# Three-part 16-bit gather tables, paired prologue banks and single one-hot operations in a four-layer graph network

## The chip, the cores and the metric

One core of one Trainium2 chip. The metric is the device time of one execution in microseconds, as the median of several runs. The kernel before was timed three times: 6723.64, 6724.72 and 6729.82 us, median 6724.72.

## The reference, cut to what matters

Two graph convolutions of two layers each over 12500 nodes of 64 features and 200000 edges, sorted by target. Layers 0 and 1 are spline convolutions: an edge's source row is multiplied by nine weight matrices, mixed by nine coefficients of the edge. Layers 2 and 3 are relational: the edge's type picks one of eight matrices. All four add a product with a root matrix and a bias.

```python
# layers 0, 1
msg = sum(B[:, k:k+1] * (x[src] @ W[k]) for k in range(9))
out = segment_sum(msg, dst, n) + x @ root + bias
# layers 2, 3
h = einsum('nd,rdf->rnf', x, W)
out = segment_sum(h[edge_type, src], dst, n) + x @ root + bias
# around them
h = maximum(layernorm(x), 0); x = x + relu(L1(relu(L0(h))))
h = maximum(layernorm(x), 0); x = x + L3(relu(L2(h)))
```

## The kernel before, in words

**Tiles and groups.** The edges lie in 1563 tiles of 128. Two small head groups hold three tiles; 390 groups of four tiles follow. Because edges are sorted by target, the targets of a group fall in a window of 40 nodes. For a group, gathered source rows (edges by 64 features) are multiplied with a one-hot matrix of edges by (matrix, node of the window), 9 x 40 or 8 x 40 columns, into the PSUM bank A (`multiply`, L799 to L802). ACT copies A to SBUF (`evacuate_A`, L531), PE multiplies it with the weights of two groups at once into Z (`project`, L804 to L812), ACT copies Z (L545), PE spreads the 40 rows of the window over 256 rows into F (`spread`, L814 to L824) and VectorE adds F to the output rows (`flush`, L1262 to L1268). Everything alternates between two buffers by the group's parity.

**Layers 0 and 1** gather each edge's row from a table in DRAM with indirect DMAs that POOL issues (L450), four for a group, into a ring of six groups. Layer 0 also sorts the edges of each group by the block of 128 nodes in which their source lies (`mark_blocks` to `keep`): the first four edges per block and group get a slot, the rest go to a spill list of two tiles per group.

**Layers 2 and 3** use that sorting. The first eight groups of a layer are done as above (plain groups: two heads and one trip of six). The other 384 groups are routed:

- `split` (VectorE L1144, ACT L509) turns the layer's input into three bf16 parts whose sum is the fp32 value, kept in SBUF as `parts`, 192 columns per block of 128 nodes.
- A *cell* is one block of nodes against a quarter (96) of the groups; there are 392 cells. For a cell SP loads its local indices to all partitions (`load_locals`, L374), VectorE makes a one-hot of them (`pick_nodes`, L1324, the operation on L1328), PE picks the rows of the block for four slots (`feed`, L861 to L872, two slots into the PSUM bank G as half 0 and two into ZY as half 1), ACT copies both halves to the buffer `y_sb` of four cells (`evacuate_Y`, L577 to L585) and issues the store to DRAM (`store_Y`, L587 to L591).
- For a routed group SP loads one row per block from that store (`load_rows`, L379), VectorE builds the one-hot of the four slots (L1453, 98 partitions by 4 x 320, bf16) and the one-hot of the two spill tiles (L1457, 128 by 2 x 320, fp32), both comparing a line of numbers in the PSUM bank C with keys; PE multiplies the slots' first two parts at full width (L1004, four products) and the third parts at half width (L1008, four), then the two spill tiles in fp32 (L1023). The spill rows come from POOL's gathers of the layer's fp32 table (L461, two for a group), into a ring of eight groups (`rows_p`); ACT writes the indices for group g + 8 behind its copy of group g (L735).

**The order of the work.** Each engine's program is written out by hand, with semaphores. In layers 2 and 3 a *prologue* feeds the first 112 cells, before any group (PE L901 to L907, ACT L626 to L631, VectorE L1369 to L1372). The main stage then has 48 trips of eight groups (`main_trip`: PE L995, ACT L719, VectorE L1448); the first 35 trips feed one cell in each group, the last 13 feed none. In the prologue ACT copies half 0, copies half 1 and issues the store of the same cell; PE's feed of the next cell waits for the copy of the same half (L865); `project` waits for the copy of half 1 because Z lies in the bank ZY. SP's queue is in order: in layer 2 it issues the stores of the table's five parts (L356, each after its part of the layer norm, `s_h`), waits for them, the root products and `split`, loads x1 back and only then runs the loads of the locals. POOL starts a layer's gathers when the table's stores have landed (L436). The plain groups use the build on L1257 (fp32, 4 x 320 columns) and the products on L801.

## Time and profile before

| | |
|---|---|
| median of three runs | 6724.72 us |
| the profiled execution | 6725.59 us |
| its span, first to last instruction | 6723.9 us |
| mean granted TensorE clock | 0.831 |
| busy: PE, VectorE, ACT, POOL | 80%, 69%, 49%, 67% |
| layer 0 | about 95 to 2035 us |
| layer 1 | about 2069 to 4004 us |
| layer 2: prologue, main stage | about 4088 to 4257 us, 4283 to 5375 us |
| layer 3: prologue, main stage | about 5418 to 5590 us, 5616 to 6710 us |

The span has four layers one after the other. PE, PEld, DVE, ACT, POOL and SP are the TensorE products, its weight loads, VectorE, ScalarE, GpSimd and SyncE; a line as L1023 is a line of the kernel. The granted clock is a share of 2.4 GHz. In a row of grouped instructions stand the line, engine, operation, output and inputs, shape and count, then the busy time and the mean of one, then the idle time of the engine before them and what ended it. An fp32 product appears as two instructions for one in the code.

### The profile page before, as it was taken

The page shows a single profiled execution, that of the slowest core. Times are in us where ns is not written, and L with a number is a line of the kernel's source. Part 1 is how long each engine was busy: PE and PEld are TensorE (multiplying, and loading weights), DVE is VectorE, ACT ScalarE, POOL GpSimd, SP SyncE. Part 2 cuts the span into 40 slices and gives each one's busy share as a digit, 9 for nine tenths or more (in the row PEclk, how much of TensorE's full clock was granted, in tenths as well). Part 3 has the DMA queues.
Part 4 walks back from the last instruction along what each step waited for, and adds up shares of the span by engine and source line. Part 5 has one row for each costly group of instructions (what it writes and reads, how often), then busy time and mean ns, then how long its engine had stood idle before and what let it go on. Part 6 is the DMA issues. An engine that isn't in the chain of part 4 may idle for free.

```text
span 6723.9 us, 192278 instructions
## 1 busy us (share of the span) xinstructions
PE 5360.0 (80%) x58014; PEld 3170.6 (47%) x58014; DVE 4667.0 (69%) x8821; ACT 3278.4 (49%) x9852; POOL 4483.9 (67%) x4738
## 2 busy tenths in 40 slices
PE   5777878787776766667666664899999958999998
PEld 3444444444444333333333333455555534555555
DVE  7777777777775444444444453698889936889898
ACT  5666666666662222222222225566665455666653
POOL 5777777777776777777777762366667623666676
PEclk9888888878887677777777765799999958999999
DMA  3111111111112111111111115566664354666643
GB/s 110 26 26 26 26 26 26 26 26 26 26 26 63 26 26 26 26 26 26 26 26 26 26 37 163 136 155 156 156 156 115 79 152 133 156 156 155 157 110 93
DMA packets 451065, 502.58 MB, mean 75 GB/s; under 512 B 119417, under 2 KB 370297, under 8 KB 450489
## 3 DMA queue, kind: packets, MB, share of 16 engines
q0 software_dynamic: 150912, 154.84, 13.9%
q1 hardware_dynamic: 212280, 231.30, 12.3%
q10 hardware_dynamic: 87808, 115.66, 5.3%
q8 instruction: 32, 0.52, 0.0%
q14 instruction: 33, 0.26, 0.0%
HBM read 366.17 MB, written 139.11 MB: 75 GB/s over the span
## 4 chain that ended last, share of the span: by engine, by line
POOL 40%; PE 28%; issue 20%; DVE 5%; DVEq 2%; ACT 2%; ACTq 1%; POOLq 1%; DMA 0%; PEldq 0%; SPq 0%
POOL rows L450 40%; PE A L1023 6%; PE A L1004 5%; PE ZY L810 4%; PE A L1008 3%; PE G L868 3%; PE F L820 3%; PE ZY L868 3%; DVEq L1263 2%; ACT wide L584 2%; DVE T L1457 1%; ACTq L590 1%; PE A L801 1%; DVE H L1267 1%; PE F L781 1%
## 5 line engine op out<-in xcount | busy, mean ns | idle before, releaser
L450 POOL DMA_INDIRECT rows<-table,index x3168 | 2992.0, 944 | 972.9 <-issue 961.4
L801 PE MATMUL A<-T,rows 128*64 128x360 f32 (+1 forms) x6336 | 1690.5, 620 | 830.8 <-DMA rows<-table,index 802.8
L461 POOL DMA_INDIRECT rows_p<-table,index_p x1536 | 1448.9, 943 | 1095.4 <-ACT index_p L735 774.2
L539 ACT ACTIVATE A_sb<-A 128x360 f32<-128x360 f32 (+1 forms) x1568 | 706.0, 450 | 1381.5 <-PE A L801 1177.1
L1253 DVE TENSOR_TENSOR T<-N,coef 128x1440 f32<-128x1440 f32 (+1 forms) x784 | 1295.9, 1653 | 81.9
L1453 DVE TENSOR_TENSOR T<-C,slots_raw 98x1280 bf16<-98x1280 f32 x768 | 1145.6, 1492 | 110.0 <-PE A L1023 108.1
L1242 DVE TENSOR_TENSOR N<-N,rel 128x160 f32<-128x160 f32 (+1 forms) x784 | 260.1, 332 | 1229.9 <-PE A L801 1216.0
L801 PEld LDWEIGHTS A<-T,rows 128*64 128x64 f32 x6336 | 410.1, 167 | 1319.0 <-DMA rows<-table,index 849.4
L810 PEld LDWEIGHTS ZY<-wide,A_sb 128*40 128x40 f32 x14112 | 730.9, 169 | 241.5 <-issue 228.1
L545 ACT ACTIVATE Z_sb<-ZY 104x64 f32<-104x64 f32 x784 | 173.4, 221 | 1164.8 <-PE ZY L810 1141.1
L810 PE MATMUL ZY<-wide,A_sb 128*40 128x64 f32 x14112 | 733.7, 286 | 0.6 <-ACT A_sb L539 0.6
L820 PEld LDWEIGHTS F<-Z_sb,R 40*128 40x128 f32 x6272 | 445.3, 200 | 503.5 <-issue 502.5
L1457 DVE TENSOR_TENSOR T<-C,spill_raw 128x640 f32<-128x640 f32 x768 | 625.2, 814 | 0.0
L1267 DVE TENSOR_TENSOR H<-F,H 128x128 f32 x1576 | 451.4, 286 | 206.3 <-DVE H L1267 177.3
L1004 PE MATMUL A<-T,wide 98*128 98x320 bf16 x3072 | 547.1, 300 | 37.0 <-issue 20.9
L1023 PE MATMUL A<-T,rows_p 128*64 128x320 f32 x3072 | 573.8, 452 | 0.0
L820 PE MATMUL F<-Z_sb,R 40*128 40x64 f32 x6272 | 553.5, 298 | 3.8 <-ACT Z_sb L545 2.5
L562 ACT ACTIVATE rows_p<-rows_p,spill_at 128x128 f32<-128x128 f32 x1536 | 486.7, 389 | 29.3 <-DVE spill_at L1295 27.2
L584 ACT ACTIVATE wide<-G 96x384 bf16<-96x384 f32 x784 | 374.9, 478 | 208.0 <-PE G L868 180.7
L555 ACT ACTIVATE R<-R_square,one 104x256 f32<-104x256 f32 x784 | 393.2, 501 | 166.2 <-ACT wide L584 166.2
L868 PE MATMUL G<-wide 128*96 (+1 forms) x1568 | 328.6, 297 | 159.7 <-ACT wide L584 84.7
L584 ACT ACTIVATE wide<-ZY 96x384 bf16<-96x384 f32 x784 | 376.8, 481 | 122.5 <-PE ZY L868 121.6
(167 smaller groups left out, 6323.1 us busy)
## 6 DMA issues: line engine op xcount, KB each, us to landing
y<-wide ACTq DMA_DIRECT2D x784, 144.0 KB
wide<-y SPq DMA_DIRECT2D x768, 147.0 KB
wide<-loc SPq DMA_DIRECT2D x784, 96.0 KB
rows<-table,index POOLq DMA_INDIRECT x3168
rows_p<-table,index_p POOLq DMA_INDIRECT x1536
table<-H SPq DMA_DIRECT2D x16, 640.0 KB, 4.0
H<-x SPq DMA_DIRECT2D x2, 3136.0 KB, 10.8
table<-x SPq DMA_DIRECT2D x4, 960.0 KB, 11.0
```

The source lines that it names most:

```text
L450: eng.indirect_dma_start(rows[:, place, t, :], None, table[l], bass.IndirectOffsetOnAxis(ap=index[:, place, t:t + 1], axis=0),).then_inc(s ...
L461: eng.indirect_dma_start(rows_p[:, place, t, :], None, table[l], bass.IndirectOffsetOnAxis(ap=index_p[:, place, t:t + 1], axis=0),).then_i ...
L539: eng.activation(at[0:height, :, :], A[par][0:height, 0:ks * WINDOW].rearrange("p (k n) -> p k n", n=WINDOW), ACT.Copy)\
L584: eng.activation(y_sb[0:SPAN, p, half * 2 * PARTSW:(half + 1) * 2 * PARTSW], Y[half][0:SPAN, 0:2 * PARTSW], ACT.Copy).then_inc(s_Y_sb[half ...
L801: return eng.matmul(A[par][half * D:(half + 1) * D, 0:LAYER_K[l] * WINDOW], rows_t, T[:, par, t, 0:LAYER_K[l] * WINDOW], start=(t < 2), st ...
L810: last = eng.matmul(Z[par * D:par * D + WINDOW, :], A_sb[:, k, par * D:par * D + WINDOW], W_sb[l][:, k, :], start=(k == 0), stop=(k == LAY ...
L820: last = eng.matmul(F[par][:, i * D:(i + 1) * D], R[par * D:par * D + WINDOW, at, i * P:(i + 1) * P], Z_sb[par * D:par * D + WINDOW, :], s ...
L868: last = eng.matmul(Y[half][0:SPAN, i * PARTSW:(i + 1) * PARTSW], pick[:, p, slot * SPAN:(slot + 1) * SPAN], parts[:, bass.ds(b, 1), :].re ...
L1004: eng.matmul(at[:, 0:REL_W], rows_y[0:BLOCKS, p, s * PARTSW:s * PARTSW + 2 * D], TB[0:BLOCKS, par, s, :], start=(s == 0), stop=False, skip ...
L1023: last = eng.matmul(at[u * D:(u + 1) * D, 0:REL_W], rows_p[:, place, u, :], TP[:, par, u, :], start=False, stop=True, skip_group_check=True)
L1253: eng.tensor_tensor(made, S[par][:, 0:tiles, :].unsqueeze(2).to_broadcast([P, tiles, ks, WINDOW]), coef[:, par, 0:tiles, :].unsqueeze(3).t ...
L1453: eng.tensor_tensor(TB[0:BLOCKS, par, :, :], line[0:BLOCKS, :].unsqueeze(1).to_broadcast([BLOCKS, SLOTS, REL_W]), slot_keys[0:BLOCKS, bass ...
```

## The change: what it does

- The tables of layers 2 and 3 hold the three bf16 parts, 192 columns, in place of 64 fp32 columns: a row has 384 bytes where it had 256. They are stored from `parts`, each part of the table after its `split` (`s_low`), and their unused rows get zeros from `slots_raw` at the kernel's start. The rings of gathered rows grow accordingly; layers 0 and 1 use their front as before.
- Gathered rows of layers 2 and 3 are multiplied in 16 bits: for a tile one full-width product (parts one and two) and one half-width product (part three) in place of one fp32 product, for the plain groups and for the two spill tiles (L1023 becomes four products). The one-hots of the plain groups and of the spill tiles become bf16.
- The slots' one-hot (L1453) and the spill one-hot (L1457) become four and two `tensor_scalar` operations of 320 columns, comparing an fp16 line in SBUF with one fp32 key per partition. The keys are scaled once at layer 2's start (`route_keys`) instead of at layer 1's start (L1321, L1322).
- In the prologue cells alternate between the bank pairs G, ZY and F0, F1. ACT copies half 0, VectorE copies half 1 behind the next cell's `pick_nodes`, and ACT issues the store of a cell behind the copy of the next one, after both copies. The feed waits for the copy of two cells before.

```diff
-        table = [nc.dram_tensor(f"table{l}", (P * P, D), FP32, kind="Internal").ap() for l in range(LAYERS)]
+        table = [nc.dram_tensor(f"table{l}", (P * P, D if l < 2 else PARTSW), FP32 if l < 2 else BF16, kind="Internal").ap()
+                 for l in range(LAYERS)]
...
+        slot_key = rel[:, 0:ROUTED * SLOTS].rearrange("p (g s) -> p g s", s=SLOTS)
+        line_h = sb("line_h", [P, REL_W], FP16)
...
-        TP = T_flat[:, SLOTS * REL_W:(SLOTS + 2 * SPILL) * REL_W].rearrange("p (a t n) -> p a t n", a=2, t=SPILL)
+        TP = T_flat[:, SLOTS * REL_W:(SLOTS + SPILL) * REL_W].bitcast(BF16).rearrange("p (a t n) -> p a t n", a=2, t=SPILL)
...
-        Y = [G, ZY]
+        Y = [[G, ZY], [F[0], F[1]]]
...
+            eng.wait_ge(s_consts, 1)
+            zeros = slots_raw[:, :, :].rearrange("p g n -> p (g n)").bitcast(BF16)[:, 0:(P - BLOCKS) // 2 * PARTSW]
+            for l in (2, 3):
+                for half in range(2):
+                    b = BLOCKS + half * (P - BLOCKS) // 2
+                    eng.dma_start(table_view(l)[:, b:b + (P - BLOCKS) // 2, :],
+                                  zeros.rearrange("p (b n) -> p b n", n=PARTSW)).then_inc(s_rest_of_table, 16)
...
+                    else:
+                        eng.wait_ge(s_low, NP * (l - 2) + i + 1)
+                        eng.dma_start(table_view(l)[:, a:b, :], parts[:, a:b, :]).then_inc(s_table, 16)
...
             def store_Y(l, cell, p):
                 r = l - 2
-                eng.wait_ge(s_Y_sb[1], cell + (r * CELLS + 2))
+                eng.wait_ge(s_Y_sb[0], cell + (r * CELLS + 3))
+                eng.wait_ge(s_Y_sb[1], cell + (r * CELLS + 3))
...
+                    def early_trip(e0, first):
                         for place in range(UNROLL):
-                            evacuate_Y(l, e0 + place, place % YRING, 0)
-                            evacuate_Y(l, e0 + place, place % YRING, 1)
-                            store_Y(l, e0 + place, place % YRING)
+                            evacuate_Y(l, e0 + place, place % YRING, 0, place % 2)
+                            if not (first and place == 0):
+                                store_Y(l, e0 + (place - 1), (place - 1) % YRING)
...
+            def multiply_parts(par, rows_t, T_t, half, first, last):
+                eng.matmul(A[par][:, 0:REL_W], rows_t[:, 0:2 * D], T_t, start=first, stop=False, skip_group_check=True)
+                return eng.matmul(A[par][half * D:(half + 1) * D, 0:REL_W], rows_t[:, 2 * D:PARTSW], T_t,
+                                  start=False, stop=last, skip_group_check=True)
...
-            def feed(l, cell, b, p, half):
+            def feed(l, cell, b, p, half, banks=0, behind=1):
                 at = cell + (l - 2) * CELLS
                 if not half:
                     eng.wait_ge(s_pick, at + 5)
-                eng.wait_ge(s_Y_sb[half], at + 1)
+                eng.wait_ge(s_Y_sb[half], at + (3 - behind))
...
                             for u in range(SPILL):
-                                last = eng.matmul(at[u * D:(u + 1) * D, 0:REL_W], rows_p[:, place, u, :],
+                                eng.matmul(at[:, 0:REL_W], rows_p[:, place, u, 0:2 * D], TP[:, par, u, :],
+                                           start=False, stop=False, skip_group_check=True)
+                            for u in range(SPILL):
+                                last = eng.matmul(at[u * D:(u + 1) * D, 0:REL_W], rows_p[:, place, u, 2 * D:PARTSW],
                                                   TP[:, par, u, :], start=False, stop=True, skip_group_check=True)
...
-                step(eng.tensor_scalar(slots_raw[:, :, :], slots_raw[:, :, :], routed[:, 0:1], None, MUL))
-                eng.tensor_scalar(spill_raw[:, :, :], spill_raw[:, :, :], routed[:, 0:1], None, MUL).then_inc(s_flags, 1)
+                eng.tensor_scalar(line_h[:, :], line_c[:, :], 1.0, None, ADD).then_inc(s_flags, 1)
...
+            def evacuate_Y(l, cell, p, banks):
+                r = l - 2
+                eng.wait_ge(s_Y[1], cell + (r * CELLS + YRING + 1))
+                eng.wait_ge(s_y_dram[p], cell * (16 // YRING) + (r * CELLS + YRING - p) * (16 // YRING))
+                eng.tensor_copy(y_sb[0:SPAN, p, 2 * PARTSW:4 * PARTSW], Y[banks][1][0:SPAN, 0:2 * PARTSW])\
+                   .then_inc(s_Y_sb[1], 1)
...
-                            eng.tensor_tensor(TB[0:BLOCKS, par, :, :],
-                                              line[0:BLOCKS, :].unsqueeze(1).to_broadcast([BLOCKS, SLOTS, REL_W]),
-                                              slot_keys[0:BLOCKS, bass.ds(at, 1), :].rearrange("p a s -> p (a s)")
-                                              .unsqueeze(2).to_broadcast([BLOCKS, SLOTS, REL_W]), ALU.is_equal)
...
+                            for slot in range(SLOTS):
+                                eng.tensor_scalar(TB[0:BLOCKS, par, slot, :], line_h[0:BLOCKS, :],
+                                                  slot_key[0:BLOCKS, bass.ds(at, 1), slot:slot + 1]
+                                                  .rearrange("p a s -> p (a s)"), None, ALU.is_equal)
+                            for u in range(SPILL):
+                                last = eng.tensor_scalar(TP[:, par, u, :], line_h[:, :],
+                                                         spill_key[:, bass.ds(at, 1), u:u + 1].rearrange("p a s -> p (a s)"),
+                                                         None, ALU.is_equal)
+                            last.then_inc(s_T, 1)
```

## Rows read from the trace of the kernel before

**Rows 1.** The page's costliest groups: xcount | busy us, mean ns | idle before

```profile
L450 POOL DMA_INDIRECT rows<-table,index x3168 | 2992.0, 944 | 972.9 <-issue 961.4
```

**Rows 2.** Stretches: length, busy PE, PEld, DVE, ACT, POOL, clock, DMA share, GB/s

```profile
4100.00:4250.00 150.00, 86.37 (x399) 53.45 (x398) 32.04 (x100) 86.30 (x200) 2.98 (x4) 0.50 0.58 165
4300.00:5100.00 800.00, 800.00 (x9724) 476.61 (x9724) 719.24 (x1081) 531.91 (x1486) 509.39 (x541) 1.00 0.64 156
5120.00:5360.00 240.00, 226.01 (x3044) 137.43 (x3040) 230.05 (x286) 99.64 (x332) 179.74 (x191) 1.00 0.36 86
```

**Rows 3.** Chain of waits by line, 4300 to 5100, then 5120 to 5360

```profile
by line: PE A L1023 23.2%; PE A L1004 18.4%; PE ZY L810 15.1%; PE A L1008 13.3%; PE G L868 10.0%; PE F L820 10.0%; PE ZY L868 10.0%
...
by line: issue 43.8%; DVE T L1457 18.9%; DVEq L1263 18.9%; DVE H L1267 6.8%; DVE T L1453 3.8%; DVEq L1267 2.4%; DVEq L1453 1.3%; DVEq L1265 0.8%; DVEq L1472 0.6%; PE A L1004 0.6%; DVEq L1452 0.6%; DVEq L1264 0.4%; PE ZY L810 0.4%; PE A L102
```

**Rows 4.** Groups of instructions, 4300 to 5100, columns as in rows 1

```profile
L1453 DVE TENSOR_TENSOR T<-C,slots_raw 98x1280 bf16<-98x1280 f32 x271 | 404.2, 1492 | 52.6 <-PE A L1023 50.9 <-issue 1.6
L1457 DVE TENSOR_TENSOR T<-C,spill_raw 128x640 f32<-128x640 f32 x270 | 219.8, 814 | 0.0
L1023 PE MATMUL A<-T,rows_p 128*64 128x320 f32 x1080 | 204.9, 458 | 0.0
L1004 PE MATMUL A<-T,wide 98*128 98x320 bf16 x1082 | 191.6, 299 | 0.0
...
L1008 PE MATMUL A<-T,wide 98*64 98x320 bf16 x1082 | 125.2, 311 | 0.0
```

**Rows 5.** Waits, 4300 to 5100: us in total, times, longest

```profile
ACT wide L584 <- PE ZY L868: 59.9, 136, 0.4
```

**Rows 6.** Timeline near 5220, POOL: start, us, what, idle before

```profile
5219.62 0.94 POOL L461 DMA_INDIRECT rows_p<-table,index_p  x1 [0.30 <-issue]
...
5220.86 0.94 POOL L461 DMA_INDIRECT rows_p<-table,index_p  x1 [0.30 <-issue]
```

**Rows 7.** Two lines after 5600: ns min/median/max, first and last start

```profile
L868 PE MATMUL ZY<-wide x560: 246/283/393, 5619.2 to 6448.1; 128*96 x181, 128*96 128x192 bf16 x6
...
L1023 PEld LDWEIGHTS A<-T,rows_p x1536: 132/136/232, 5618.0 to 6709.7; 128*64 128x64 f32 x192
```

**Rows 8.** Timeline of the prologue, one cell to the next

```profile
4151.45 0.49 ACT L584 ACTIVATE wide<-G 96x384 bf16<-96x384 f32 x1 [0.60 <-PE G L868]
...
4152.11 0.55 PE L868 MATMUL G<-wide 128*96 x2 [0.60 <-ACT wide L584]
...
4152.92 0.49 ACT L584 ACTIVATE wide<-G 96x384 bf16<-96x384 f32 x1 [0.60 <-PE G L868]
```

**Rows 9.** DMAs: two from the chain of waits, one from the issues

```profile
5436.60 5.39 DMA y<-wide
...
3998.93 3.08 DMA rows<-table,index
...
x<-H SPq DMA_DIRECT2D x4, 640.0 KB, 2.9
```

**Rows 10.** L461, 4300 to 5100 and 5120 to 5360; L1328, 4300 to 5100

```profile
L461 POOL DMA_INDIRECT rows_p<-table,index_p x541: 938/944/990, 4299.9 to 5099.7; - x181
...
L461 POOL DMA_INDIRECT rows_p<-table,index_p x191: 940/944/953, 5120.0 to 5359.5; - x191
...
L1328 DVE TENSOR_SCALAR wide<-wide,nth x270: 307/310/332, 4301.0 to 5098.0; 128x384 bf16<-128x384 f16 x135
```

**Rows 11.** Timeline of layer 2's start, POOL and DVE

```profile
4050.40 1.28 POOL L440 DMA_INDIRECT rows_head<-table,index_head  x1 [0.30 <-issue]
4050.78 1.49 DVE L1154 TENSOR_TENSOR wide<-T,wide 128x1280 bf16<-128x1280 f32 x1
...
4051.98 1.10 POOL L440 DMA_INDIRECT rows_head<-table,index_head  x1 [0.30 <-issue]
```

**Rows 12.** Groups of instructions, 4100 to 4255: one with a PSUM source

```profile
L1224 DVE TENSOR_SCALAR N<-N 128x320 f32<-128x320 f32 x1 | 0.5, 500 | 1.0 <-issue 1.0
```

More of the change, by code:

```diff
@@ L450, in _ @@
                                 eng.indirect_dma_start(
-                                    rows[:, place, t, :], None, table[l],
+                                    rows[l][:, place, t, :], None, table[l],
                                     bass.IndirectOffsetOnAxis(ap=index[:, place, t:t + 1], axis=0),
@@ L575, in keep, with evacuate_Y @@
                 last.then_inc(s_kept, 1)
-            def evacuate_Y(l, cell, p, half):
+            def evacuate_Y(l, cell, p, half, banks=0):
                 at = cell + (l - 2) * CELLS
@@ L584, in evacuate_Y @@
                 eng.activation(y_sb[0:SPAN, p, half * 2 * PARTSW:(half + 1) * 2 * PARTSW],
[L585 removed]
+                               Y[banks][half][0:SPAN, 0:2 * PARTSW], ACT.Copy).then_inc(s_Y_sb[half], 1)
             def store_Y(l, cell, p):
                 r = l - 2
[L589 removed]
+                eng.wait_ge(s_Y_sb[0], cell + (r * CELLS + 3))
+                eng.wait_ge(s_Y_sb[1], cell + (r * CELLS + 3))
                 eng.dma_start(y_dram[r].rearrange("(e j) n -> e j n", j=SPAN)[bass.ds(cell, 1), :, :]
@@ L864, in feed @@
                     eng.wait_ge(s_pick, at + 5)
-                eng.wait_ge(s_Y_sb[half], at + 1)
+                eng.wait_ge(s_Y_sb[half], at + (3 - behind))
                 for i in range(2):
                     slot = 2 * half + i
-                    last = eng.matmul(Y[half][0:SPAN, i * PARTSW:(i + 1) * PARTSW],
+                    last = eng.matmul(Y[banks][half][0:SPAN, i * PARTSW:(i + 1) * PARTSW],
                                       pick[:, p, slot * SPAN:(slot + 1) * SPAN],
@@ L913, in head @@
                     for t in range(HEADS[i]):
-                        last = multiply(l, i, HEADS[i], t, rows_head[i][:, t, :])
+                        last = multiply(l, i, HEADS[i], t, rows_head[l][i][:, t, :])
                     last.then_inc(s_A, 1)
@@ L922, in trip_of @@
                         eng.wait_ge(s_rows[place][0], w * 32 + 32)
-                        multiply(l, par, GROUP, 0, rows[:, place, 0, :])
-                        multiply(l, par, GROUP, 1, rows[:, place, 1, :])
+                        multiply(l, par, GROUP, 0, rows[l][:, place, 0, :])
+                        multiply(l, par, GROUP, 1, rows[l][:, place, 1, :])
                         if not par:
@@ L927, in trip_of @@
                         eng.wait_ge(s_rows[place][1], w * 32 + 32)
-                        multiply(l, par, GROUP, 2, rows[:, place, 2, :])
-                        multiply(l, par, GROUP, 3, rows[:, place, 3, :]).then_inc(s_A, 1)
+                        multiply(l, par, GROUP, 2, rows[l][:, place, 2, :])
+                        multiply(l, par, GROUP, 3, rows[l][:, place, 3, :]).then_inc(s_A, 1)
                         if not par:
@@ L1347, in _ @@
                     eng.wait_ge(s_flags, 1)
-                    step(eng.tensor_scalar(line, line_c[:, :], 1.0, None, ADD))
+                    settled()
+                    route_keys()
                 eng.tensor_scalar(node_w[l], node_c[:, 0:REL_W if l >= 2 else WINDOW], -float(WINDOW), None, ADD).then_inc(s_sweep, 1)
@@ L1368, in _, with early_trip @@
                 if l >= 2:
-                    with eng.Fori(0, EARLY // UNROLL) as trip:
-                        e0 = eng.snap(trip * UNROLL, min_val=0, max_val=CELLS)
+                    def early_trip(e0, first):
                         for place in range(UNROLL):
                             pick_nodes(l, e0 + place, place % YRING)
+                            if not (first and place == 0):
+                                evacuate_Y(l, e0 + (place - 1), (place - 1) % YRING, 1 - place % 2)
+                    early_trip(0, True)
+                    with eng.Fori(0, EARLY // UNROLL - 1) as trip:
+                        early_trip(eng.snap(trip * UNROLL + UNROLL, min_val=0, max_val=CELLS), False)
+                    evacuate_Y(l, EARLY - 1, (EARLY - 1) % YRING, 1)
                 def trip_of(n, g0, tile0, route, first, m):
```

82 lines of the change are left out of this document (47 added, 35 removed).

## Prediction

> **What bounds the kernel now.** I began with the page's costliest groups, to see which layers the change can reach. POOL's row gathers of layers 0 and 1 take 0.944 us each and have 0.30 us of POOL's own issue before almost every one [rows 1]: 3168 of them are some 3960 us of the 6723.9 us span. The change leaves these gathers as they are, so that part should stay. I then cut the rest into stretches. Layers 2 and 3 are alike, and each has three stages [rows 2]: a prologue of 112 cells in which no engine is busy more than 58% and TensorE has its lower clock (0.50, the 1.2 GHz level); a feeding stage of 280 groups in which PE is busy all 800 of 800 us at clock 1.00; and a tail of 104 groups without feeding in which VectorE is busy 230 of 240 us, PE 226.
>
> The chain of waits says which of these binds. In the feeding stage it is PE alone: L1023, the spill products in fp32, holds 23.2% of it, the largest share [rows 3]. In the tail it is VectorE and its queue (L1457, L1263, issue) [rows 3]. What the reader should see beside this is the next limit. In the tail POOL starts a gather every 1.24 us (5219.62, 5220.86) with nothing but its own 0.30 us between them [rows 6]: two per group make 2.48 us, and the tail runs at (6709.7 - 6448.1) / 104 = 2.515 us per group [rows 7]. VectorE binds there by 0.03 us. In the feeding stage a group takes 800 / 270.5 = 2.957 us (1082 / 4 groups, rows 4), so POOL waits. ACT waits for PE only 59.9 of 800 us [rows 5]; without that wait its own work would take (800 - 60) / 270.5 = 2.735 us.
>
> **The change part by part.**
>
> *Spill products in three 16-bit parts.* L1023 now holds 0.232 x 2.957 = 0.686 us of a group [rows 3]. In its place come two full-width and two half-width 16-bit products of the same 320 columns. These are half of what L1004 and L1008 do, four and four of the same shapes, which hold 18.4% and 13.3%, 0.544 + 0.393 us [rows 3, 4]. Half is 0.469 us, a gain of 0.22. But part of the 0.937 us is the change of shape between the two lines, which comes once whether two or four follow. Four columns passes at L1004's 0.136 us would be 0.544 us, a gain of 0.14; if all that serial time also had another change of shape in it, nothing would be gained. I take 0.15, nearer the serial reading, from ends of 0 and 0.22. A group of 2.957 - 0.15 = 2.81 us is still above ACT's 2.735 and POOL's 2.48. 280 groups, two layers: 560 x 0.147 = 82 us (0 to 123).
>
> *One-hot operations.* VectorE's L1453 and L1457 take 1.492 + 0.814 us per group [rows 4]. Six 16-bit operations replace them. L1328 is of that kind with 384 columns instead of 320, and takes 0.310 us [rows 10]; six are at most 1.86 us, 0.45 less. In the feeding stage PE hides all of it: worth nothing there. In the tail the end is set next by POOL. Its ring holds eight groups, so at the tail's start 96 groups are left to gather: 96 x 2.48 = 238 us, then one landing, 3.08 us [rows 9], 241 to 243 against 261.6 now. PE alone would be quicker: 226 us busy in 240 us, so about 2.37 a group, less 0.15. The gain is 19 us a layer, 38 in all; if POOL has lost some of its lead at the start, or PE adds small waits, half of that.
>
> *Paired banks in the prologue.* A cell now lasts 1.47 us (4151.45 to 4152.92): ACT empties G, PE refills it, ACT may empty it again [rows 8], and ACT empties ZY and issues the store besides. The change gives each cell the other pair of banks and moves the second evacuation to VectorE. ACT keeps one 0.49 us evacuation and the store. VectorE gets L1328 and a PSUM copy of 384 columns, for which a 320-column operation on PSUM at 0.500 us is the nearest row [rows 12], about 0.6: 0.9 us a cell. The new wait is in the store: it is issued for the cell before, behind ACT's next evacuation, and waits for VectorE too. The four y buffers then make the bound. Evacuation to store takes one cell plus about 0.2 us, the store must land, and then the buffer's fourth next cell starts: 4P = P + 0.25 + landing. A landing of 3.4 us gives P = 1.22. The rows nearest are another store at 2.9 us and one y store at 5.39, at the start of a prologue with other loads in flight [rows 9]. I take 3.4, nearer the settled store. With 2.9 P is 1.05; with 4.7, half way up, P would be 1.65 and the prologue 20 us a layer longer. At 1.22: 224 x 0.25 = 56 us (-40 to 94).
>
> *Plain groups.* Eight groups a layer multiply in 16 bits, with VectorE's build unchanged in size: 16 groups at the same 0.15 to 0.3 us, 4 us.
>
> *Costed at nothing.* Four zero stores and two of the four old copies change places on SP in front of layer 0's table stores, which wait for their layer norm anyway; ACT and POOL wait for them tens of us later. Table stores of layers 2 and 3 wait for the last split part instead of the norm, so SP's loads queued behind them and POOL's first gathers come about 10 us later; the gathers are 43 x 1.24 = 54 us inside a prologue of 140 or more, and the loads come behind root products that end later still. The key scaling leaves layer 1's start (about 2 us) and comes back at layer 2's in a smaller form. If these covers fail, some 5 to 10 us are lost.
>
> **Sum.** 82 + 38 + 56 + 4 = 180 us off the profiled execution's 6725.6 us (span 6723.9), which is 0.9 us above the median of the runs: 6724.7 - 180 = 6545 us.
>
> **A rule that speaks against it.** The six operations run beside POOL's gathers. The rows show no effect of that kind yet: gathers take 0.938 to 0.990 us with L1328 in every group and 0.940 to 0.953 without it, and L1328 stays within 0.307 to 0.332 [rows 10]. The Trainium skill, page SBUF — State Buffer, section Who interferes with whom, states that a tensor_scalar in VectorE's two-port modes and GpSimd exclude each other for a whole instruction, so that descriptor generation for POOL's DMAs starves; by that rule the first rival below comes true, by the rows the sum above.
>
> **The rivals.**
>
> 1. *Slower: POOL's gathers are held up at L461.* If each gather waited out VectorE's new work, a group would take POOL 2.48 + 1.86 = 4.34 us, and a main stage 376 x 4.34 = 1632 us against 829 + 262 now: +541 a layer, about 6725 + 1082 - 60 = 7745 us. It decides from the point where 376 x 2G passes 1091 + 30, a gather period G of 1.49 us, 0.25 above today's. For it: at layer 2's start two gathers stand 1.58 us apart while VectorE works with two SBUF inputs [rows 11]. Against: rows 10. Chance 0.07.
> 2. *Slower: a gather of 384-byte rows costs by its bytes.* 0.944 x 1.5 + 0.30 = 1.72 us; 376 x 3.43 = 1290, +199 a layer: some 7065 us. Nothing in the rows has another row size. Chance 0.03.
> 3. *ACT keeps the feeding stage.* It has 60 us of slack in 800, in an order tied to PE's; the 82 us stay away: 6627. Chance 0.15.
> 4. *The prologue gains nothing,* because stores take 4.2 us: 6601. Chance 0.12.
> 5. *Both bounds are kinder:* 1.05 us a cell, 0.22 us a group: 6545 - 38 - 41 = 6466. Chance 0.12.
> 6. *The parts cancel* (stores at 4.7 us and no gain from 16 bits): no change. Chance 0.03.
>
> **How the numbers follow.** The forecast has 0.48, the likeliest. The range takes in rivals 3 to 5 and the bounds of the terms, 6440 to 6660 (3 and 4 together are 6683, and less likely), and leaves out 1, 2 and 6. A difference of 0.2%, 13 us, is about what a measurement of this kernel can tell from no change. Faster: 0.48 + 0.15 + 0.12 + 0.12 = 0.87. Same 0.03. Slower 0.10.
>
> **What would show it.** Right: the spill line's share of PE's chain falls from 0.69 to about 0.54 us and the feeding stage to 2.8 us a group with PE still full; in the tail POOL's gathers follow each other without a wait and PE waits for rows_p; prologue cells start about 1.2 us apart, with ACT or VectorE waiting for the y store. Wrong: gathers longer than 0.99 us in either stage (rivals 1, 2), PE idle on ACT in the feeding stage (3), cells still 1.47 us apart (4). Layers 0 and 1 should show the same times to within a few us; if they do not, something outside these terms moved.

## The result and the profile after

The changed kernel takes 6691.9 us (median, 6691.3 to 6692.9) beside 6726.9 for the kernel before: ratio 0.9947, 95% interval 0.9935 to 0.9959. It is faster by 35 us, where 180 were forecast, and 6691.9 lies above the forecast range. The first feed product of layer 2 starts at 4087.9 us (before: 4088.9), so layers 0 and 1 are as they were; everything happened in layers 2 and 3.

The stages of both layers, from the first and last starts of PE's lines (prologue: first to last feed product ahead of the plain groups; passage: on to the first spill product; feeding: on to the last feed product; tail: on to the last spill product), layer 2 / layer 3 in us:

| stage | before | after | both layers | forecast |
|---|---|---|---|---|
| prologue | 167.5 / 171.6 | 141.9 / 142.3 | -55 | -56 |
| passage (plain groups) | 29.3 / 28.5 | 34.6 / 36.6 | +13 | -4 |
| feeding | 827.5 / 830.1 | 814.5 / 813.7 | -29 | -82 |
| tail | 261.8 / 261.9 | 277.4 / 283.6 | +37 | -38 |

The stretches of the changed kernel, prologue, feeding and tail (length, then busy PE, PEld, DVE, ACT, POOL, clock, DMA share, GB/s), which answer to [rows 2]:

```profile
4100.00:4220.00 120.00, 79.97 (x376) 52.01 (x376) 73.82 (x188) 45.51 (x94) 13.21 (x14) 0.50 0.68 198
4300.00:5060.00 760.00, 754.28 (x9421) 468.12 (x9418) 511.46 (x2093) 499.34 (x1439) 600.49 (x522) 1.00 0.70 170
5120.00:5340.00 220.00, 201.72 (x2590) 117.40 (x2588) 135.24 (x572) 85.42 (x285) 171.26 (x160) 1.00 0.38 91
```

VectorE was relieved as meant (719 of 800 us busy became 511 of 760), but POOL went from 64% busy to 79% with the same two gathers per group. The chain of waits by line over the same three stretches, for the last two beside [rows 3]:

```profile
by line: DMA y<-wide 92.6%; issue 5.5%; ACTq L614 3.0%; ACT wide L607 1.2%; ACTq L613 0.5%; ACTq L658 0.2%; ACTq L606 0.1%
...
by line: PE A L1041 18.8%; PE ZY L846 18.0%; PE A L1045 13.5%; PE F L856 10.5%; PE ZY L904 10.2%; PE G L904 10.2%; PE A L1060 9.3%; PE A L1063 8.8%; issue 0.8%
...
by line: issue 30.9%; POOL rows_p L484 29.9%; DMA rows_p<-table,index_p 14.9%; PE A L1060 5.0%; PE A L1041 4.2%; PE ZY L846 3.3%; PE A L1063 3.3%; PE A L1045 2.5%; ACT R L578 1.8%; PE F L856 1.6%; ACT index_p L764 0.8%; POOLq L480 0.7%; ACT
```

The prologue is bound by the round trip of the y store. The feeding stage is still PE's, at 813.7 / 280 = 2.906 us a group: the spill products (L1060 and L1063, 18.1%) hold 0.526 us of the chain instead of 0.686, but the projection on L846 has grown from 15.1% of 2.957 (0.447 us) to 18.0% (0.523). The tail is POOL's: its gathers, the issue between them and their landings hold 76% of the chain. The gathers themselves, feeding and tail (duration ns min/median/max), beside [rows 10]:

```profile
L484 POOL DMA_INDIRECT rows_p<-table,index_p x522: 940/1057/1653, 4299.3 to 5059.9; - x174
...
L484 POOL DMA_INDIRECT rows_p<-table,index_p x160: 940/996/1419, 5119.1 to 5338.8; - x160
```

Before, no gather of 732 took over 0.990 us; now the median is over that and the longest takes 1.65. The timeline near 4502 us (start, us, what, idle before), its VectorE and POOL lines, shows when:

```profile
4500.60 0.94 POOL L484 DMA_INDIRECT rows_p<-table,index_p  x1 [0.31 <-issue]
4500.68 1.13 DVE L1512 TENSOR_SCALAR T<-line_h,rel 98x320 bf16<-98x320 f16 x4 [0.51 <-PE A L1063]
4501.74 0.51 DVE L1516 TENSOR_SCALAR T<-line_h,locals 128x320 bf16<-128x320 f16 x2
4501.85 1.43 POOL L484 DMA_INDIRECT rows_p<-table,index_p  x1 [0.30 <-issue]
4502.16 0.31 DVE L1372 TENSOR_SCALAR wide<-wide,nth 128x384 bf16<-128x384 f16 x1
```

Seven 16-bit operations follow each other without a gap. The gather that starts just ahead of the run (4500.60) takes 0.94 us; the one that starts inside it (4501.85) ends 0.81 us after its last operation. In the whole trace 810 gathers start inside such a run of six or seven operations. Of these 383, which start 0.10 to 0.79 us into the run, end 0.12 to 0.18 us after its last operation; 353, which start later, end 0.81 to 0.82 us after it; 72 take no more than 1.0 us. This is the theory that the experiments test: **a run of 16-bit VectorE operations holds up the gathers that start inside it.** The feeding stage pays nothing for it while POOL still has its lead of groups; the tail does.

### The profile page after: what moved, and what is told of

Its sections match the earlier page's. It is cut to its first block, busy times and chain, and to the rows that moved or that the text cites. A ratio compares the mean times of both kernels' runs of the same rounds, so it can differ in the third digit from the quotient of the medians.

```text
span 6690.4 us, 199420 instructions
## 1 busy us (share of the span) xinstructions
PE 5325.3 (80%) x58014; PEld 3188.6 (48%) x58014; DVE 4207.4 (63%) x12117; ACT 3162.5 (47%) x9626; POOL 4772.9 (71%) x4738
## 4 chain that ended last, share of the span: by engine, by line
POOL 41%; PE 28%; issue 18%; DMA 6%; DVE 3%; ACT 1%; POOLq 1%; DVEq 1%; ACTq 0%; SPq 0%
POOL rows L473 38%; PE ZY L846 5%; PE A L1041 5%; DMA y<-wide 4%; POOL rows_p L484 3%; PE A L1045 3%; PE F L856 3%; PE A L1060 3%; PE G L904 2%; PE ZY L904 2%; PE A L1063 2%; DMA rows_p<-table,index_p 1%; PE A L831 1%; PE F L810 1%; DVEq L1303 1%
## 5 line engine op out<-in xcount | busy, mean ns | idle before, releaser
L831 PE MATMUL A<-T,rows 128*64 128x360 f32 x6240 | 1662.3, 619 | 836.5 <-DMA rows<-table,index 809.3
L484 POOL DMA_INDIRECT rows_p<-table,index_p x1536 | 1742.7, 1135 | 765.9 <-issue 418.4
L1512 DVE TENSOR_SCALAR T<-line_h,rel 98x320 bf16<-98x320 f16 x3072 | 769.2, 312 | 432.0 <-PE A L1063 429.4
L846 PEld LDWEIGHTS ZY<-wide,A_sb 128*40 128x40 f32 x14112 | 735.4, 170 | 243.1 <-issue 231.4
L846 PE MATMUL ZY<-wide,A_sb 128*40 128x64 f32 x14112 | 737.5, 287 | 0.6 <-ACT A_sb L562 0.6
L846 PE MATMUL ZY<-W,A_sb 128*40 128x64 f32 x12544 | 429.2, 221 | 3.0 <-ACT A_sb L562 2.1
L572 ACT ACTIVATE R_square<-place_c,offset 128x256 f32<-128x256 f32 x784 | 394.7, 503 | 60.8 <-issue 30.8
L846 PEld LDWEIGHTS ZY<-W,A_sb 128*40 128x40 f32 x12544 | 386.0, 117 | 76.3 <-issue 37.4
L1516 DVE TENSOR_SCALAR T<-line_h,locals 128x320 bf16<-128x320 f16 x1536 | 388.2, 293 | 0.0
L607 ACT ACTIVATE wide<-G 96x384 bf16<-96x384 f32 x672 | 320.9, 478 | 131.3 <-DMA y<-wide 75.3
```

Source lines behind the costliest of these rows:

```text
L484: eng.indirect_dma_start(rows_p[:, place, t, :], None, table[l], bass.IndirectOffsetOnAxis(ap=index_p[:, place, t:t + 1], axis=0),).then_i ...
L572: eng.activation(R_square[:, :], place_c[:, :], ACT.Square, bias=offset[:, bass.ds(pair, 1)])\
L831: return eng.matmul(A[par][half * D:(half + 1) * D, 0:LAYER_K[l] * WINDOW], rows_t, T[:, par, t, 0:LAYER_K[l] * WINDOW], start=(t < 2), st ...
L846: last = eng.matmul(Z[par * D:par * D + WINDOW, :], A_sb[:, k, par * D:par * D + WINDOW], W_sb[l][:, k, :], start=(k == 0), stop=(k == LAY ...
L1512: eng.tensor_scalar(TB[0:BLOCKS, par, slot, :], line_h[0:BLOCKS, :], slot_key[0:BLOCKS, bass.ds(at, 1), slot:slot + 1] .rearrange("p a s - ...
```

## The experiments

Twelve kernels. The mean of all 1536 spill gathers comes from the page's costliest groups; stages are those of the table above, layer 2 / layer 3.

| run | edit | us | ratio to before (95%) | feeding | tail | gather ns |
|---|---|---|---|---|---|---|
| before | | 6726.9 | | 827.5 / 830.1 | 261.8 / 261.9 | 943 |
| after | | 6691.9 | 0.9947 (0.9935-0.9959) | 814.5 / 813.7 | 277.4 / 283.6 | 1135 |
| e1 | wide 32-bit one-hots | 6663.3 | 0.9906 (0.9891-0.9921) | 814.1 / 811.9 | 266.6 / 266.7 | 944 |
| e2 | before + six one-hots | 6764.0 | 1.0055 (1.0042-1.0069) | 827.8 / 830.6 | 282.3 / 283.1 | 1157 |
| e3 | before + paired prologue | 6677.5 | 0.9926 (0.9912-0.9940) | 832.9 / 833.2 | 261.8 / 261.7 | 943 |
| e4 | Z in bank C | 6671.3 | 0.9913 (0.9900-0.9927) | 801.0 / 813.6 | 282.1 / 284.5 | 1127 |
| e5 | breaks | 6633.4 | 0.9863 (0.9848-0.9878) | 811.5 / 813.8 | 253.3 / 254.4 | 945 |
| e6 | e1 + e4, line in bank N | 6626.8 | 0.9853 (0.9838-0.9868) | 794.4 / 793.6 | 266.5 / 266.5 | 944 |
| e7 | e6, spill one-hots in 16 bits | 6654.1 | 0.9888 (0.9873-0.9904) | 796.0 / 795.8 | 282.2 / 279.5 | 1112 |
| e8 | e4 + e5 | 6599.6 | 0.9812 (0.9799-0.9825) | 796.2 / 796.4 | 253.4 / 254.1 | 951 |
| e9 | e4, line in PSUM | 7068.7 | 1.0508 (1.0490-1.0525) | 934.7 / 938.4 | 344.5 / 343.0 | 943 |
| e10 | e8 with two breaks | 6595.5 | 0.9804 (0.9788-0.9820) | 796.5 / 793.9 | 252.0 / 256.0 | 986 |
| e11 | e3 + six one-hots + breaks | 6661.1 | 0.9902 (0.9885-0.9919) | 830.6 / 831.7 | 254.0 / 254.1 | 948 |
| e12 | e7, one break | 6612.3 | 0.9829 (0.9816-0.9843) | 796.2 / 796.4 | 258.8 / 259.0 | 948 |

### Is it the one-hot operations? (e1, e2)

e1 puts the two wide operations back into the changed kernel; e2 puts the six small ones into the kernel before, where the spill one-hots are written in 32 bits. The edit of e1, shortened:

```diff
-for slot in range(SLOTS): eng.tensor_scalar(TB[..., slot, :], line_h[0:BLOCKS, :], slot_key[...], None, ALU.is_equal)
-for u in range(SPILL):    eng.tensor_scalar(TP[:, par, u, :], line_h[:, :], spill_key[...], None, ALU.is_equal)
+eng.tensor_tensor(TB[0:BLOCKS, par, :, :], line (32 bits, bank C), slot keys, ALU.is_equal)
+eng.tensor_tensor(TP[:, par, :, :], line, spill keys, ALU.is_equal)
```

> The changed kernel with one part taken back: the two broadcast tensor_tensor one-hots from the 32-bit line in bank C in place of the six 16-bit tensor_scalar ones; tables, products and the paired prologue stay. Theory: a run of back-to-back 16-bit VectorE operations holds a spill gather that starts inside it until the run ends. Then the gathers go back from a mean of 1.14 us to .94-.97, GpSimd's lead over TensorE stays level in the feeding stage, the tail goes from 2.69-2.74 us per group to 2.48-2.52, and the feeding stage stays at 2.91 us per group, since there TensorE and ScalarE's copy of the second half set it: 6640 to 6655 us. Rival 1: the gathers are long because of the 16-bit table (384-byte rows) or because TensorE and its reads changed; then their mean stays at 1.13 and the time within 10 us of 6692. Rival 2: GpSimd sets the feeding stage too; then that stage falls to 2.81 us per group and the time to 6590-6600.

> The kernel before with only the six tensor_scalar one-hots (16-bit line, scalar keys); tables and products stay in 32 bits, so the spill one-hots are written in 32 bits; the prologue stays unpaired. Theory (runs of 16-bit VectorE operations hold gathers): 512-byte gathers are stretched too, mean well over 1.05 us, GpSimd's period in the tail rises from 2.52 to 2.65-2.75 us, the feeding stage stays near 2.957, where TensorE sets it: 6745 to 6770 us, slower than before. Rival (the 16-bit tables stretch the gathers): gathers stay at .94-.97 and the time within 10 us of 6727.

The same row of e1 and of e2 (all spill gathers: busy, mean ns, idle before):

```profile
L485 POOL DMA_INDIRECT rows_p<-table,index_p x1536 | 1450.5, 944 | 1000.6 <-ACT index_p L765 648.4
```

```profile
L463 POOL DMA_INDIRECT rows_p<-table,index_p x1536 | 1776.5, 1157 | 833.9 <-issue 444.8
```

Gathers of 384-byte rows take 0.944 us beside wide one-hots, gathers of 256-byte rows 1.157 beside the six (the expectations of e2 and e11 say 512 bytes, but a row of the old table has 256). So it is the one-hots and not the table. e2 lies inside its theory's interval and is slower than before, all of it in the tail (+20.5 and +21.2 us). e1 missed its interval by 8 us: the tail came to 2.56 us a group, not to 2.48-2.52. Its chain over 5120 to 5340 us says why: with the wide operations VectorE binds the tail again.

```profile
by line: issue 42.2%; DVE T L1517 19.3%; DVEq L1304 17.9%; DVE H L1308 6.5%; DVE T L1513 3.0%; DVEq L1308 2.1%; DVEq L1513 1.6%; PE A L1042 1.6%; PE ZY L847 0.9%; PE A L1046 0.9%; DVEq L1306 0.8%; PE A L1061 0.7%; DVEq L1512 0.5%; PE F L857
```

The feeding stage stayed at 2.90 with gathers at 0.944, so what holds it there is not POOL.

### What holds the feeding stage? (e4, e6)

e4 moves the projection's result Z from the bank that half 1 of Y uses to bank C. The projection then no longer waits for ACT's copy of half 1. e6 does the same with the wide one-hots of e1, whose line moves to bank N. The edit, shortened:

```diff
+Zs = [Z, Z, C[0:PAIR, 0:D], C[0:PAIR, 0:D]]
...
-    eng.wait_ge(s_Y_sb[1], cell + ((l - 2) * CELLS + 2))
...
-    last = eng.matmul(Z[par * D:par * D + WINDOW, :], ...
+    last = eng.matmul(Zs[l][par * D:par * D + WINDOW, :], ...
```

> The changed kernel with the projection Z of layers 2 and 3 in bank C instead of the bank that the second half of Y uses, and so without the projection's wait for ScalarE's copy of that half. Theory: the projection goes back from .52 to .45 us per group and TensorE needs 2.83 us per group, but stretched gathers cost GpSimd 2.91, so the stage gains only until GpSimd's lead of some 17 us is used up, earlier than in the changed kernel: 6655 to 6680 us, with the tail unchanged at 2.7 us per group. Rival: the projection's wait is only the place where TensorE waits for ScalarE, which sets the stage: time within 6 us of 6692, the wait moved to the feeding products.

> Both earlier edits at once: wide 32-bit one-hots (the line now in bank N, written anew ahead of each layer's main trips) and the projection Z in bank C. Theory: with GpSimd freed, what holds the feeding stage at 2.91 us per group is the projection's wait for ScalarE's copy of the second half; without it TensorE needs 2.83-2.84 us, the period that the run with Z in its own bank showed while GpSimd's lead lasted: 560 groups by 0.065-0.075 below the run with wide one-hots alone: 6620 to 6632 us. The tail stays at 2.56, where VectorE sets it. Rival 1: VectorE, busy 92% of that stage with the wide one-hots, sets it too and the gain stays under 15 us: 6648 to 6663. Rival 2: none of the wait is worth anything once GpSimd is free: within 6 us of 6663.

In the changed kernel PE waits on L846 for ACT's second copy in 65 projections of 131 (waits, 4300 to 5060: total us, times, longest):

```profile
PEld ZY L846 <- issue: 19.3, 66, 0.3
...
PEld ZY L846 <- ACT wide L607: 14.9, 65, 0.2
```

With Z in its own bank and the stretched gathers (e4), layer 2 feeds 13.5 us faster and layer 3 not at all. (The traced execution of e4, 6681.9 us, is the slowest of its five; the others took 6664.7 to 6671.4 us, so they gained 10 to 17 us more, in stages that no trace shows.) In layer 3 (5900 to 6380 us) POOL issues without a rest and PE waits for its rows:

```profile
POOL rows_p L485 <- issue: 93.3, 306, 0.3
PEld A L1059 <- DMA rows_p<-table,index_p: 15.5, 31, 1.2
PE A L1059 <- DMA rows_p<-table,index_p: 8.7, 21, 1.0
```

With Z in its own bank and free gathers (e6), both layers feed at 2.835 us a group, and no wait of L846 for ACT is left. The chain over 4300 to 5060 has the projection at 11.8% instead of 18.0:

```profile
by line: PE A L1041 14.3%; PE C L846 11.8%; PE F L856 10.7%; PE A L1045 10.3%; PE ZY L904 9.2%; PE G L904 7.8%; issue 7.5%; PE A L1060 7.1%; PE A L1063 6.8%; ACT wide L609 4.3%; ACTq L616 3.5%; ACT A_sb L564 1.9%; ACT index_p L766 1.1%; ACT
```

These shares are parts of the chain and not the times of a line: the group got 0.07 us shorter, the projection's share 0.19, because the chain now runs in part through ACT (L609, L616). Both came out inside their theory's interval. So two limits stood behind each other in the feeding stage: the projection's wait at 2.91, and POOL at the same 2.9.

### Can the hold be taken away without the wide operations? (e5, e8)

The six 16-bit operations stay; between any two VectorE copies one column from PSUM. e8 has this and Z in bank C.

```diff
 for slot in range(SLOTS):
+    if slot:
+        eng.tensor_copy(apart[:, par, slot:slot + 1], N[:, 0:1])
     eng.tensor_scalar(TB[0:BLOCKS, par, slot, :], line_h[0:BLOCKS, :], ...
 for u in range(SPILL):
+    eng.tensor_copy(apart[:, par, SLOTS + u:SLOTS + u + 1], N[:, 0:1])
     last = eng.tensor_scalar(TP[:, par, u, :], line_h[:, :], ...
```

> The changed kernel with one thing added: between any two of the six 16-bit one-hots VectorE copies one 32-bit column from PSUM to SBUF, so that the six no longer run back to back. Theory: a gather that starts inside a run of 16-bit VectorE operations is held until the first break in that run; with a break behind each operation of .28 us the mean gather falls from 1.14 to 0.95-1.05 us and GpSimd's period from 2.9 to 2.5-2.65 us, its lead in the feeding stage stays level, the tail falls from 2.67-2.73 to 2.50-2.60 us per group; the feeding stage stays at 2.91 (project waits for ScalarE there): 6655 to 6670 us. Rival: a small operation in between makes no break, or a gather is held by the share of time that such operations take; then the mean stays over 1.10 and the time at 6685 to 6705.

> The changed kernel with the breaks between the one-hots and with Z in bank C. Theory: feeding stage 2.83-2.84 us per group, since GpSimd's period is under that and VectorE has room, tail 2.50-2.60: 6612 to 6632 us. Rival: gathers are still held enough (mean over 1.1 us) that GpSimd's lead runs out and sets the feeding stage: 6650 us and more.

The gathers of e5's feeding stage (min/median/max):

```profile
L485 POOL DMA_INDIRECT rows_p<-table,index_p x524: 938/944/1013, 4299.7 to 5059.8; - x175
```

Four lines of its timeline, VectorE:

```profile
4501.73 0.30 DVE L1515 TENSOR_SCALAR T<-line_h,rel 98x320 bf16<-98x320 f16 x1
4501.95 0.15 DVE L1514 COPY apart<-N 128x1 f32<-128x1 f32 x1
4502.01 0.29 DVE L1515 TENSOR_SCALAR T<-line_h,rel 98x320 bf16<-98x320 f16 x1
4502.22 0.15 DVE L1514 COPY apart<-N 128x1 f32<-128x1 f32 x1
```

The 16-bit work is the same and takes as long, yet the gathers are back at 0.944: the five copies alone free POOL. The time came out 22 us below the interval of the theory, since the tail fell to 2.44 us a group, under the 2.50 that I had taken for POOL's floor: POOL's ring holds eight groups, and a lead that is level at the stage's end can be spent in the tail. PE sets the tail, as its chain (5120 to 5320) shows:

```profile
by line: PE A L1042 23.9%; PE ZY L847 16.6%; PE A L1046 14.5%; PE A L1061 14.0%; PE F L857 10.7%; PE A L1064 9.4%; issue 2.9%; DVE T L1515 2.1%; DVEq L1304 1.5%; DVE T L1520 1.5%; DVE apart L1514 1.3%; DVE apart L1519 0.6%; DVE H L1308 0.3%
```

e8 has both cures: 6599.6 us, 12 under the lower end, with the feeding stage at 2.844.

### What does a hold need? (e7, e10, e12, e9)

e7 is e6 with only the two spill one-hots in 16 bits. e12 puts one break between its wide slot operation and these two. e10 is e8 with two breaks, ahead of slot 2 and ahead of the spill pair.

> As the kernel with wide one-hots and Z in bank C, but the two spill one-hots as 16-bit tensor_scalar operations again, the four slot one-hots as one wide 32-bit operation. Theory: runs of two operations (0.5 us) hold few gathers for a short time (mean 0.98-1.03 us, GpSimd's period 2.56-2.66), VectorE is relieved of 0.3 us per group, so the tail goes from 2.56 to 2.52-2.60 and the feeding stage stays at 2.83-2.84: 6615 to 6632 us, about level with its neighbour. Rival: even so short a run holds most gathers, since GpSimd falls into step with it: mean over 1.1, tail 2.65 and more, 6640 to 6660.

> As the kernel with breaks and Z in bank C, with two breaks per group in place of five: runs of two one-hots, the last pair followed by the pick in the feeding stage. Theory: two operations back to back are enough to hold a gather (in the run with wide slot one-hots pairs gave a mean of 1.12): mean gather 1.05-1.2 us, tail 2.55-2.70, 6625 to 6660 us. Rival: GpSimd gets its turn at either break and only the longer run with the pick counts: mean under 1.0 in the tail and a time within 10 us of 6600.

e7 went the rival's way: a pair is enough. Its tail near 5202 us, VectorE and POOL:

```profile
5199.08 1.49 DVE L1515 TENSOR_TENSOR T<-N,rel 98x1280 bf16<-98x1280 f32 x1
5199.20 0.94 POOL L486 DMA_INDIRECT rows_p<-table,index_p  x1 [0.30 <-ACT index_p L766]
...
5201.45 1.49 DVE L1515 TENSOR_TENSOR T<-N,rel 98x1280 bf16<-98x1280 f32 x1 [0.43 <-PE A L1063]
5201.78 2.06 POOL L486 DMA_INDIRECT rows_p<-table,index_p  x1 [0.30 <-issue]
5202.85 0.53 DVE L1520 TENSOR_SCALAR T<-line_h,locals 128x320 bf16<-128x320 f16 x2
```

The gather at 5201.78 starts 1.07 us before the pair and would have ended before it; it ends at 5203.84, 0.46 us after the pair. Of e7's gathers from 5130 to 5330 us, all that start between 0.3 us into the wide operation and its end finish 0.46 to 0.47 us after the pair, and those that start up to 0.2 us into it take 0.94 (as the one at 5199.20). In e6, where a wide operation follows the wide operation, none is held. So the hold begins in the operation *ahead of* the first 16-bit one. It needs more than one such operation behind it: in the feeding stages of the kernel before, e1, e3 and e6 the pick, a single 16-bit operation, follows the wide one-hots without a gap, and none of the 167 gathers that start over 0.25 us into the wide operation ahead of it takes more than 1.0 us. e12 was made to test just that:

```diff
 eng.tensor_tensor(TB[0:BLOCKS, par, :, :], ...
+eng.tensor_copy(apart[:, par:par + 1], N[:, 0:1])
 for u in range(SPILL):
     last = eng.tensor_scalar(TP[:, par, u, :], line_h[:, :], ...
```

> As the kernel with one wide operation for the slots and two 16-bit operations for the spill one-hots (6654 us), with one break (a copy of one column from PSUM) between the wide operation and the two. Theory, from that run's timeline: there a gather that started in the wide operation was held until .465 us after the pair behind it, although the wide operation holds none when another wide one follows; so a hold begins with the operation ahead of the run. With the break ahead of the pair, gathers that start in the wide operation are free again and only those that start in the break or the pair are held, by at most .25 us: mean 0.95-1.00 us in place of 1.12, tail 2.45-2.56, 6600 to 6625 us. Rival: the pair itself or the wide operation holds them: mean over 1.08, tail 2.65 and more, 6645 to 6660.

Its gathers, 4300 to 5060 us (min/median/max):

```profile
L487 POOL DMA_INDIRECT rows_p<-table,index_p x535: 938/944/1077, 4300.2 to 5058.8; - x179
```

One break took 42 us off e7, as expected. e10, with three pairs and two breaks, gave a mean of 0.986 and 6595.5 us, level with five breaks: its rival's case, 0.96 and 0.99 us in the two tails. A pair behind a break holds little; a pair behind a long operation holds much.

e9 reads the line for the six operations from PSUM in 32 bits and puts no breaks between them.

> Z in bank C, and the six one-hots as tensor_scalar operations without breaks, but their line read as 32-bit numbers from PSUM (bank N) in place of 16-bit numbers from SBUF. Theory: a gather is held by runs of operations whose source and result both lie in SBUF; six operations back to back that read PSUM hold none: gathers at .944 us, the time set by VectorE (some .39 us each) at 6615 to 6650 us. Rival: any run of VectorE operations without a break holds a gather, whatever it reads; the run is then 2.3 us long, the mean gather 1.2 us and more, and the time over 6680 us.

Its timeline near 4500 us, VectorE and POOL:

```profile
4499.73 1.93 DVE L1516 TENSOR_SCALAR T<-N,rel 98x320 bf16<-98x320 f32 x4
4499.76 0.94 POOL L486 DMA_INDIRECT rows_p<-table,index_p  x1 [0.30 <-ACT index_p L766]
4501.01 0.95 POOL L486 DMA_INDIRECT rows_p<-table,index_p  x1 [0.30 <-issue]
4501.57 1.00 DVE L1520 TENSOR_SCALAR T<-N,locals 128x320 bf16<-128x320 f32 x2
4502.26 0.94 POOL L486 DMA_INDIRECT rows_p<-table,index_p  x1 [0.30 <-issue]
```

A run of 2.84 us without a gap, and every gather at 0.94 or 0.95: a run alone holds nothing, it matters what its operations read. e9 changes the place (PSUM) and the width (32 bits) of the source at once; which of the two frees the gathers was not separated. The theory's gathers came true and its time did not, because one such operation takes 0.54 us and not 0.39, and VectorE then sets everything.

### The other two parts (e3, e11)

e3 is the kernel before with the paired prologue alone; e11 adds the six one-hots with breaks to it, so it is e5 with tables and products in 32 bits.

> The kernel before with only the paired prologue. Theory: the prologue gains what it gained in the changed kernel, 26.7 and 29.3 us, the rest stays, since the 6 to 8 us that each layer loses between prologue and feeding stage go with the 16-bit plain products: 6668 to 6675 us. Rival: that loss goes with the pairing (the work that used to be done beside the longer prologue now waits behind it): 6682 to 6690 us.

> The kernel before with the paired prologue and the six one-hots with breaks, tables and products in 32 bits. Theory: gathers of 512 bytes at .944 us; the feeding stage stays at 2.96-2.98 us per group, where TensorE sets it, the tail goes from 2.52 to 2.45-2.52: 6662 to 6680 us, so that the 16-bit tables and products are worth 30 to 45 us in the kernel with breaks (6633). Rival: the gain of the kernel with breaks comes from the one-hots alone and the tables are worth nothing: within 8 us of 6633.

In e3 the prologues last 138.8 and 139.7 us, 28.7 and 31.9 less, and the passage 31.5 and 32.7, 2.2 and 4.2 more. The feeding stage is 3 to 5 us a layer longer than before; that stays unexplained, and e11 has 3 and 2 us of it. So of the passage's 13 us some 6 go with the pairing and 7 with the 16-bit plain groups, and e3 lies between its two cases. e11 lies 1 us under its interval. Beside e5, 16-bit tables and products are worth 28 us with Z in its old bank: 37 us gained in the feeding stages, 13 lost in the passages. In the tail they are worth nothing: 254.0 and 254.1 with 32-bit spill products, 253.3 and 254.4 with 16-bit ones. PE sets both tails; e11's chain from 5120 to 5340 us, beside that of e5 above:

```profile
by line: PE A L1014 27.8%; PE A L1033 22.1%; PE ZY L819 18.3%; PE A L1018 16.2%; PE F L829 13.1%; issue 2.6%
```

From the start of one kind of product to the start of the next, a group of the tail spends 0.75 us on the spill products in e11 and 0.65 in e5, but 0.30 and then 0.35 on the slots' third parts, and 0.45 and then 0.50 on the projection: what the one saves the others lose.

## Why the prediction was wrong

**Prologue: right** (-55 for -56), and the bound is the one named, the round trip of the y store. That the number fits so closely is in part luck: cells last 142.1 / 111 = 1.28 us and not 1.22, but before they lasted 169.55 / 111 = 1.53 in the mean and not the 1.47 of the one that was read, and the two misses cancel.

**Spill products: the price was nearly right, its effect was not.** By shares of the chain the spill lines fell by 0.160 us a group, for 0.15 forecast. By the starts of PE's products the saving is 0.12, and most of it lies in the G feed ahead of them. A feed and the spill products behind it, before and then after:

```profile
4501.97 0.37 PE L868 MATMUL G<-wide 128*96 x2
4502.27 0.76 PE L1023 MATMUL A<-T,rows_p 128*64 128x320 f32 x4
4502.96 0.37 PE L868 MATMUL ZY<-wide 128*96 x2
```

```profile
4502.49 0.37 PE L904 MATMUL G<-wide 128*96 x2
4502.69 0.43 PE L1060 MATMUL A<-T,rows_p 128*128 128x320 bf16 x2
4503.06 0.33 PE L1063 MATMUL A<-T,rows_p 128*64 128x320 bf16 x2
4503.31 0.37 PE L904 MATMUL ZY<-wide 128*96 x2
```

In the mean of both feeding stages the spill products went from 0.69 to 0.65 us, the G feed from 0.30 to 0.21. The failed step is "A group of 2.957 - 0.15 = 2.81 us is still above ACT's 2.735": it took ACT's spare 0.07 us a group as slack, though L846 waits for ACT's copy of half 1 of the group before. With PE quicker that copy came too late, and some 0.07 us of the 0.12 went into the wait (rival 3's mechanism, at a third of the term's gain kept instead of none). e6 shows it: without the wait a group takes 2.835 us, and the two feeding stages are 70 us shorter than before, of 82 forecast. The wait is L807 of the kernel before; its price was the question when that copy ends and when PE arrives, and it was not asked.

**One-hots and tail: wrong in sign** (+37 for -38). The failed paragraph is "A rule that speaks against it". It set rows of single operations, L1328 once a group, against a rule on VectorE and GpSimd, and took 0.938 to 0.990 us for the case of six in a row. The prediction's own sign of being wrong, gathers longer than 0.99 us, came true in both stages (medians 1.057 and 0.996). e5 shows that single operations with a break between them hold next to nothing (mean 0.945), so [rows 10] could not have shown the hold. Rival 1 had the mechanism, at a chance of 0.07 and with a price for the full wait; its own break-even was a gather period of 1.49 us, and the feeding stage came to 2.906 / 2 = 1.45, just short of it, the tail to 1.33-1.36. By the page SBUF — State Buffer of the Trainium skill, section Who interferes with whom, a tensor_scalar that runs in a two-port mode and a GpSimd operation exclude each other, while an operation with at most one SBUF input outside these modes does not contend. The traces agree with both halves where six operations follow each other, 1.157 us in e2 and 0.943 in e9, though none shows the mode itself; for single operations they show almost no exclusion, 0.945 in e5.

Without the hold the tail still gains only 8 us a layer (e5), not 19. "PE alone would be quicker: 226 us busy in 240" counted busy time and took the saved 0.15 off it; PE alone needs 2.44 us a group there, with 16-bit or 32-bit spill products (e11).

**Plain groups: wrong in sign** (+7 for -4, and +6 of the pairing that was not priced). PE's plain products and heads, before and then after:

```profile
L801 PE MATMUL A<-T,rows 128*64 128x320 f32 x48 | 9.1, 494 | 0.8 <-DVE T L1257 0.8
...
L801 PE MATMUL A<-T,rows_head 128*64 128x320 f32 x6 | 2.4, 755 | 2.5 <-DVE T L1257 2.5
```

```profile
L837 PE MATMUL A<-T,rows 128*64 128x320 bf16 x24 | 8.1, 339 | 0.0
L836 PE MATMUL A<-T,rows 128*128 128x320 bf16 x24 | 7.8, 327 | 1.0 <-DVE T L1297 1.0
...
L836 PE MATMUL A<-T,rows_head 128*128 128x320 bf16 x3 | 1.3, 448 | 5.5 <-DVE T L1297 5.5
```

Before, 48 products of 494 ns, 23.7 us in sum, lie in 9.1 us of busy time, so they run beside each other; their 16-bit successors start one after the other, 0.24 to 0.41 us apart, and the two lines together are busy for 13.2 us. And PE waits 5.5 us for VectorE's first build instead of 2.5, which now stands in VectorE's queue behind the last copies of Y.

**What was costed at nothing** stayed at nothing: layer 2 begins at the same time, and from layer 2's last spill product to layer 3's first feed it is 42.7 us before and 43.1 after. Rival 2 (bytes of a row) falls with e1. The misses add up: tail 75, feeding 53, passage 17, together 145 of the 180.

The runs point to a kernel that beats both: six 16-bit one-hots with two or five breaks, Z in bank C, at 6595.5 and 6599.6 us, 1.9 to 2.0% under the kernel before.

## What to carry to other kernels

A row that shows an operation once between others says nothing of the same operation six times in a row: ask for the timeline of the new pattern, and look for the case that the trace does not have. Where VectorE works on SBUF in 16 bits beside gathers that GpSimd issues, put an operation that reads PSUM between any two (here a one-column copy of 0.15 us was enough: 6691.9 us became 6633.4). And take the spare time of an engine as slack only where no wait ties its order to the engine that is made faster.

## What the runs showed of the hardware that was not expected

A gather started inside a run of 16-bit SBUF operations ends at one of a few fixed distances after the run, however long it had been going: in the changed kernel 0.12 to 0.18 us when it started in the first 0.8 us of the run and 0.81 to 0.82 us when later, 0.46 to 0.47 us after the pair in e7's tail. A run of two is enough if a long operation stands ahead of it, and the hold then begins some 0.25 us into that operation, though the same operation holds nothing in front of another wide one (e6: 0.944) or of one 16-bit operation alone (167 gathers, none over 1.0 us). A break takes the hold away, even though the six operations then still cover most of the time. Why is open. That VectorE takes hold of something shared with GpSimd for its next operation as soon as the present one runs would fit the early begin and the break, but not the single pick, unless the pick's own wait for a semaphore keeps it apart; this was argued from these rows and not tried by itself.
